# Centring a tile in the turn of its transposition, and TensorE's work in the feed-forward grouped by tile form

**Profiler page.** The page is one execution under the profiler, slowest core; times in us unless marked ns, Lnnn a source line. Parts: engine busy times, 40 slices in busy tenths (PEclk is TensorE's granted clock), DMA queues, the critical chain, the costliest instruction groups (busy, mean ns, idle before and its releaser), DMA issues. The chain is left out here.

```text
span 1718.2 us, 29319 instructions
## 1 busy us (share of the span) xinstructions
PE 1454.1 (85%) x9688; PEld 761.2 (44%) x9713; DVE 974.6 (57%) x2925; ACT 823.1 (48%) x1347; POOL 318.8 (19%) x322
## 2 busy tenths in 40 slices
PE   3645446979997799995999987999899899999998
PEld 1311114933336744442555554666466533333332
DVE  3231111178883378875667766998355555555554
ACT  1132221156761177775888855666333233333432
POOL 7777760000000000002000003232255100000000
PEclk9655556989998999996999987999899899999999
DMA  4798883200001200002000001111000000000000
GB/s 71 48 77 55 53 49 42 82 16 1 1 1 46 61 1 2 1 1 77 2 2 2 2 1 32 48 49 48 22 0 0 1 6 20 25 19 19 19 19 31
DMA packets 61344, 45.20 MB, mean 26 GB/s; under 512 B 10042, under 2 KB 54211, under 8 KB 61112
## 3 DMA queue, kind: packets, MB, share of 16 engines
q1 hardware_dynamic: 54840, 37.25, 12.3%
q0 software_dynamic: 6400, 6.57, 5.2%
HBM read 21.96 MB, written 6.81 MB: 17 GB/s over the span
## 5 line engine op out<-in xcount | busy, mean ns | idle before, releaser
L493 POOL DMA_INDIRECT e_rows<-in_item_emb_dram,e_ids x200 | 189.0, 945 | 63.3 <-issue 60.0
L812 ACT ACTIVATE f_g<-f_pf,gelu_b 128x400 f32<-128x400 f32 x256 | 139.1, 600 | 17.4 <-PE f_pf L756 15.4
L1657 DVE TENSOR_SCALAR x_hm<-x_pf,x_b 128x512 f32<-128x512 f32 x100 | 75.1, 751 | 117.7 <-PE x_pf L1560 117.7
L674 PE MATMUL c_po<-region,toep 100*100 (+3 forms) x1024 | 120.1, 278 | 16.6 <-PEq L95 7.8
L1616 ACT ACTIVATE x_hm<-x_pf,x_b 128x512 f32<-128x512 f32 x100 | 68.7, 687 | 129.9 <-PE x_pf L1560 129.9
L674 PEld LDWEIGHTS c_po<-region,toep 100*100 100x100 f32 (+1 forms) x1024 | 116.7, 175 | 20.0 <-issue 19.6
L541 PE MATMUL e_pz<-ident,e_rows 128*128 128x128 f32 x100 | 27.7, 433 | 110.9 <-DMA e_rows<-in_item_emb_dram,e_ids 110.8
L756 PE MATMUL f_pf<-f_z,d1c 64*64 64x400 f32 x1024 | 118.0, 534 | 0.0
L1560 PE MATMUL x_pf<-x_xn,x_w1c 64*128 64x512 f32 x400 | 113.8, 645 | 0.0
L858 DVE BATCH_NORM_STATS2 f_stats<-conv_out 100x6 f32<-100x64 f32 x512 | 108.6, 220 | 0.0
L1567 PE MATMUL x_po<-x_hm,x_w 128*64 128x512 f32 x400 | 106.9, 616 | 0.0
(11 more groups left out here) (256 smaller groups left out, 3139.4 us busy)
## 6 DMA issues: line engine op xcount, KB each, us to landing
toep<-lag_kernels SPq DMA_DIRECT2D x32, 314.1 KB
region<-e_x SPq DMA_DIRECT2D x100, 64.0 KB
out_dram<-x_outs SPq DMA_DIRECT2D x25, 256.0 KB, 2.0
r_wa<-expert_w SPq DMA_DIRECT2D x64, 64.5 KB, 1.8
r_wb<-expert_w SPq DMA_DIRECT2D x64, 64.5 KB, 1.8
e_rows<-in_item_emb_dram,e_ids POOLq DMA_INDIRECT x200
expert_w<-in_r_w_dram SPq DMA_DIRECT2D x1, 2193.0 KB, 7.8
e_dft<-in_dft_dram SPq DMA_DIRECT2D x1, 315.6 KB
```

The lines of the kernel that those rows point to most:

```text
L493: pool.indirect_dma_start(rows[:, t % SLOTS, q * HID:(q + 1) * HID], None, D["item_emb"], bass.IndirectOffsetOnAxis(ap=ids[:, token:token ...
L674: mm = pe.matmul(po[k][bank][0:NJ, (2 * po_par + ch) * NB:(2 * po_par + ch + 1) * NB], toep[0:rows, k, 2 * bank + ch, a:a + SEQ - 1:2], G. ...
L812: act.activation(g[:, n % 2, 2 * ck + par, :], pf[2 * ck + par][:, 0:COLS], ACT.Gelu, bias=G.gelu_b[:, layer, ck:ck + 1]).then_inc(gelu_do ...
L1657: dve.tensor_scalar(hm[:, 1, ck, :], pf[1][:, :], b1[:, ck:ck + 1], 0.0, ALU.add, ALU.max).then_inc(relu1, 1)
```

**Timings so far.**

| what | value |
|---|---|
| median of 3 runs | 1728.2 us (1721.74 to 1728.52) |
| profiled execution: its own time, its span | 1720.1 us, 1718.2 us |
| mean granted clock of TensorE over the span | 0.896 |
| busy: TensorE, VectorE, ScalarE, GpSimd | 85%, 57%, 48%, 19% |
| embedding, 0 to 275 us: e_z add on VectorE (L612), mean of one | 0.692 us |
| feed-forward of layer 0, 380 to 480 us: TensorE, VectorE, ScalarE busy, clock | 98.8, 88.6, 69.3 us, 1.00 |
| same stretch: records of the up projection (16 a tile) | 312, so 19.5 turns of 5.13 us |
| same stretch: VectorE idle before L872, waiting for f_square | 7.9 us, 0.4 us a turn |
| feed-forward of layer 1, 660 to 760 us: TensorE, VectorE, ScalarE busy, clock | 100.0, 83.1, 74.7 us, 1.00 |
| same stretch: f_z copy on ScalarE (L820), mean of one | 0.514 us |
| layer 1, one turn of TensorE from 702.33 us, start of a group to start of the next: keep, down, out, up, back, in, up | 0.86, 1.50, 0.49, 0.84, 0.47, 0.44, 0.84: 5.44 us |

**Task.**

```python
x = item_emb[input_ids] + pos_emb[None, :, :]      # (128, 200, 64), float32
x = _ln(x, ln0_w, ln0_b)
for l in range(L):                                 # L = 2
    f = jnp.fft.rfft(x, axis=1, norm='ortho')
    y = jnp.fft.irfft(f * w, n=seq_len, axis=1, norm='ortho')
    x = _ln(y + x, fln_w[l], fln_b[l])
    h = jax.nn.gelu(jnp.einsum('bsh,hf->bsf', x, d1_w[l]) + d1_b[l], approximate=False)   # 64 -> 256
    h = jnp.einsum('bsf,fh->bsh', h, d2_w[l]) + d2_b[l]                                   # 256 -> 64
    x = _ln(h + x, iln_w[l], iln_b[l])
```

**Patch.** In the embedding TensorE and VectorE treat centring, variance and normalisation of tile t in turn t, so that the turn of tile t is complete before TensorE waits for the rows of tile t+1; two pieces of preparation on VectorE move by one turn. In the feed-forward TensorE's turn becomes: in (s), back (s-3), keep (s-2), out (s-5, layer 1), down (s-2), both halves of up (s). ScalarE's turn becomes: z (s), square (s-3), stream (s-5, layer 1), c2 (s-2), both gelu pairs (s). VectorE's turn in the feed-forward stays. Products, shapes and buffers are the same.

```diff
--- before.py
+++ after.py
@@ -529,7 +529,7 @@
                               stop=True).then_inc(prep_made, 1)
 
                 def step(t, k):
-                    m = t - 1
+                    m = t
                     if t == PREP:
                         lags()
                     if t == PREP + 1:
@@ -547,7 +547,7 @@
                         pe.matmul(L.centered[:, :], G.center_m[:], z[:, :], start=True,
                                   stop=True).then_inc(L.centered_ready, 1)
                         pe_variance(pe, G, L, m)
-                run_unrolled(pe, NT, 1, step)
+                run_unrolled(pe, NT, 0, step)
                 ssm_on_tensor(pe)
 
             @block.scalar
@@ -621,9 +621,9 @@
                         lags()
                     if t == PREP + 1:
                         folds()
-                    if PREP + 4 <= t < PREP + 7:
-                        ssm_on_vector[t - PREP - 4]()
-                run_unrolled(dve, NT, 1, step)
+                    if PREP + 3 <= t < PREP + 6:
+                        ssm_on_vector[t - PREP - 3]()
+                run_unrolled(dve, NT, 0, step)
                 ssm_on_vector[3]()
 
 
@@ -759,7 +759,7 @@
                     mm.then_inc(up_made, 1)
 
                 def step(s, k):
-                    m, d, b, o = s - 1, s - 2, s - 3, s - 5
+                    d, b, o = s - 2, s - 3, s - 5
                     if exists(s, NT):
                         pe.wait_ge(scaled_ready, s + 1)
                         at_least(pe, z_ready, s)
@@ -769,20 +769,17 @@
                             mm = pe.transpose(pz[:, q * NJ:(q + 1) * NJ], scaled[:, k, q * PC:(q + 1) * PC],
                                               G.flip[:])
                         mm.then_inc(z_turned, 1)
-                    if exists(m, NT):
-                        pe.wait_ge(z_ready, m + 1)
-                        up(m, 0)
+                    if exists(b, NT):
+                        pe.wait_ge(c2_ready, b + 1)
+                        at_least(pe, back_done, b - 1)
+                        for q in range(SEQ_TILE):
+                            mm = pe.transpose(pback[1 - k][0:NJ, q * PC:(q + 1) * PC],
+                                              c2[:, 1 - k, q * NJ:(q + 1) * NJ], G.ident[:])
+                        mm.then_inc(back_turned, 1)
                     if exists(d, NT):
                         at_least(pe, c2_ready, d)
                         pe.matmul(pv[:, 0:COLS], G.keep[:, layer, :], z[:, d % 3, :], start=True, stop=False,
                                   skip_group_check=True)
-                        pe.wait_ge(gelu_done, 4 * d + 4)
-                        for ck in range(2):
-                            for par in range(2):
-                                mm = pe.matmul(pv[quad(par), 0:COLS], G.d2c[:, layer, ck, :],
-                                               g[:, k, 2 * ck + par, :], start=False, stop=(ck == 1),
-                                               skip_group_check=True)
-                        mm.then_inc(down_made, 1)
                     if last and exists(o, NT):
                         pe.wait_ge(back_done, o + 1)
                         at_least(pe, z_ready, min(s + 1, NT))
@@ -791,15 +788,18 @@
                             mm = pe.transpose(pz[:, q * NJ:(q + 1) * NJ], back_rows[:, 1 - k, q * PC:(q + 1) * PC],
                                               G.ident[0:NJ, 0:NJ])
                         mm.then_inc(out_turned, 1)
-                    if exists(m, NT):
-                        up(m, 1)
-                    if exists(b, NT):
-                        pe.wait_ge(c2_ready, b + 1)
-                        at_least(pe, back_done, b - 1)
-                        for q in range(SEQ_TILE):
-                            mm = pe.transpose(pback[1 - k][0:NJ, q * PC:(q + 1) * PC],
-                                              c2[:, 1 - k, q * NJ:(q + 1) * NJ], G.ident[:])
-                        mm.then_inc(back_turned, 1)
+                    if exists(d, NT):
+                        pe.wait_ge(gelu_done, 4 * d + 4)
+                        for ck in range(2):
+                            for par in range(2):
+                                mm = pe.matmul(pv[quad(par), 0:COLS], G.d2c[:, layer, ck, :],
+                                               g[:, k, 2 * ck + par, :], start=False, stop=(ck == 1),
+                                               skip_group_check=True)
+                        mm.then_inc(down_made, 1)
+                    if exists(s, NT):
+                        pe.wait_ge(z_ready, s + 1)
+                        up(s, 0)
+                        up(s, 1)
                 run_unrolled(pe, NT, 5 if last else 3, step)
 
             @block.scalar
@@ -813,29 +813,28 @@
                                        bias=G.gelu_b[:, layer, ck:ck + 1]).then_inc(gelu_done, 1)
 
                 def step(s, k):
-                    m, d, b, o = s - 1, s - 2, s - 3, s - 5
+                    d, b, o = s - 2, s - 3, s - 5
                     if exists(s, NT):
                         act.wait_ge(z_turned, s + 1)
                         at_least(act, down_made, s - 2)
                         act.activation(z[:, s % 3, :], pz[:, 0:COLS], ACT.Identity).then_inc(z_ready, 1)
-                    if exists(m, NT):
-                        gelu(m, 0)
+                    if exists(b, NT):
+                        act.wait_ge(back_turned, b + 1)
+                        at_least(act, back_done, b - 1)
+                        act.activation(square[:, 1 - k, :], pback[1 - k][0:NJ, :], ACT.Square).then_inc(square_ready, 1)
+                    if last and exists(o, NT):
+                        act.wait_ge(out_turned, o + 1)
+                        act.activation(G.t_flat[:, o * COLS:(o + 1) * COLS], pz[:, 0:COLS], ACT.Identity,
+                                       bias=G.vec[:, 8 + layer:9 + layer],
+                                       scale=G.out_scale[:, layer:layer + 1]).then_inc(out_ready, 1)
                     if exists(d, NT):
                         act.wait_ge(down_made, d + 1)
                         at_least(act, back_turned, d - 1)
                         act.activation(c2[:, k, :], pv[:, 0:COLS], ACT.Identity,
                                        bias=G.d2bc[:, layer:layer + 1]).then_inc(c2_ready, 1)
-                    if last and exists(o, NT):
-                        act.wait_ge(out_turned, o + 1)
-                        act.activation(G.t_flat[:, o * COLS:(o + 1) * COLS], pz[:, 0:COLS], ACT.Identity,
-                                       bias=G.vec[:, 8 + layer:9 + layer],
-                                       scale=G.out_scale[:, layer:layer + 1]).then_inc(out_ready, 1)
-                    if exists(m, NT):
-                        gelu(m, 1)
-                    if exists(b, NT):
-                        act.wait_ge(back_turned, b + 1)
-                        at_least(act, back_done, b - 1)
-                        act.activation(square[:, 1 - k, :], pback[1 - k][0:NJ, :], ACT.Square).then_inc(square_ready, 1)
+                    if exists(s, NT):
+                        gelu(s, 0)
+                        gelu(s, 1)
                 run_unrolled(act, NT, 5 if last else 3, step)
 
             @block.vector
```

**After the run.** Run time went down by 1.6%.

The changed kernel takes 1697.1 us (median of 4 runs, 1695.7 to 1701.2) against 1726.3 us (median of 4, 1721.7 to 1728.5): ratio 0.9838, 95% interval 0.981 to 0.9866.

A forecast was written before the change was run, and what follows sets the result against it. The prediction took late gathers to bound the embedding, TensorE both feed-forwards, with a new ring of waits in layer 1. Embedding 5.8, layer 0 10.6 and layer 1 1.5 sum to 18 us off 1728.2: 1710 us, range 1695 to 1722.

The forecast's parts named there:

- Fewer changes of tile form: Layer 0 feed-forward, TensorE: changes per turn go from five to three, about 0.16 us each, 0.33 us off a turn.
- the step that failed: Layer 0 feed-forward: TensorE is the limit at 5.13 us a turn, which becomes about 4.8 with two fewer form changes.
- Its figure for layer 0: Layer 0 feed-forward: two fewer form changes a turn over 32 tiles take off 10.6 us.
- VectorE's floor: Layer 0 feed-forward: VectorE needs 4.7 us a turn, 5.13 less 0.4 of waiting for the square.
- Embedding: forecast 5.8 us: End of the embedding: the last tile is centred near 260.05 instead of 265.86, 5.8 us off the path into convolution 0.
- the 1.5 us counted for it: Layer 1 feed-forward: 1.5 us gained, half of the 3 that overlap of activations may give.
- a ring of waits: Layer 1 feed-forward: up, both gelu pairs, z copy, transposition back to the stream, down; 5.48 us, turn as long as before.
- The opposite outcome: Both feed-forwards: ScalarE's ring and VectorE's buffers stretch turns 0.2 us, 12.8 in all, giving 1735 us; slower by over 0.5%: 0.04.

**Why the prediction was right, and which of its terms were off.**

The kernel became 1.6% faster, 1697.1 us instead of 1726.3. The forecast was faster, 1710 us within 1695 to 1722: direction and range held, the size was too small by 13 us. The main cause of the gain is layer 0's feed-forward, and in it the fewer changes of tile form. Its turn, from one keep (the product of the kept part of z) to the next, fell from 5.12 us on average (4.95 and 5.3 alternating) to 4.61 us, 14.9 us over its 31 distances. Two mechanisms share these, each shown by a run of its own: about 10.8 us come from the changes of form, 4.1 us from waits that ended. Its drain, the work behind the last keep, fell by 3.2 us.

**Fewer changes of tile form: forecast 0.33 us a turn, held.** In layer 0 TensorE changes its tile form, between full, column-halved and 64 x 64 products, five times a turn before and three times after. With down and up interleaved again in layer 0 of the changed kernel, five changes, nothing else new, the turn went from 4.61 to 4.92 us and the kernel from 1697.1 to 1705.7 us. In the kernel before with only the transposition back and ScalarE's square moved to the front of the turn, five changes as well, the turn was 4.96 us. So two changes cost 0.31 to 0.35 us, about 0.16 us each, the figure that the forecast had read from the distance of two weight loads. Layer 1 agrees: six changes went in turns of 5.44 us, four in 5.10. The Trainium skill says in "TensorEngine Tiling (Array Packing)", section "Tiling Modes", that a change of tiling mode drains the engine, and a change of tile within a mode does not; the traces agree as far as time shows it: two up groups one after the other take 1.51 us, two separated ones 0.84 each.

**Layer 0's waits on VectorE: the step that failed.** The forecast took 5.13 us as TensorE's own work and subtracted the 0.33 from it. TensorE's own work was 4.96; the other 0.16 were waits of 0.3 us in every second turn for `f_scaled`, which VectorE made late because the square of the finished tile came at the end of ScalarE's turn. They were in the trace before, 3.7 us in 100 us of layer 0 on the weight load of that transposition, and the forecast left them out. Its figure for layer 0, 10.6 us off the turns, was therefore short of the 14.9 measured. With only the transposition back and the square moved to the front of the turn and all form changes left in, every turn took 4.96 us, `f_scaled` was ready 3.8 us early, and the kernel took 1716.9 us instead of 1728.1. The forecast also set VectorE's floor at 4.7 us a turn; that was wrong, as VectorE ran turns of 4.61 us in the changed kernel, without a wait for the square, 96.3 us busy in 100. Whether it could go lower was not tried.

**Drains: not in the forecast.** At the end of each layer the transposition back of the last but one tile no longer stands behind the last down group. From the last keep to the next stage layer 0 took 13.56 us before and 10.35 after, layer 1 15.25 and 11.69. The run with only this group and its square moved had 9.94 and 11.64 us, so their early place alone does it. That is 6.8 us. The starts of the layers, up to the first keep, took 0.5 and 1.1 us longer in the changed kernel's profile, 9.49 and 9.65 us. No run ties that to the new order. With the same order up to the first keep, the run with the transposition to the stream behind down took 7.96 us in both layers, at a granted clock of 0.73 and 0.76 over the first 10 us, where the changed kernel had 0.53 and 0.50; and the run with only the embedding changed, so with the old order, took 9.54 us in layer 0, at 0.51.

**Embedding: forecast 5.8 us, held.** The last tile was centred 7.75 us behind the start of its transposition before, 1.89 us after. From that transposition to the first product of the convolution 25.5 us passed in four profiles with the old embedding and 19.1 to 19.2 us in four with the new one: 6.3 us. Up to the end of the last tile's last activation it is 15.4 us before and 9.6 after, so 5.8 us lie in the chain that the forecast names; what saves the other 0.5 us behind it is open. In the second profile of the kernel before, the last tile was centred 6.90 us behind its transposition and that chain took 13.8 us, yet the convolution began 25.6 us behind it as well: in that execution something else than this chain set the start. With this part alone the kernel took 1719.5 us against 1728.1, ratio 0.9959 (0.9943 to 0.9976).

**Layer 1: the turn held, the 1.5 us counted for it did not.** The forecast added up a ring of waits that the new order closes, 5.48 us, and counted 1.5 us for activations that overlap. The turn measured 5.47 us after 5.44 before, although TensorE had 0.4 us less to do, and the 31 distances together gave 0.2 us. The layer's 2.7 us come from its drain, 3.6 us, less its longer start, so that 1.5 and 2.7 lie close to each other is luck. In the ring the copy of z on ScalarE stands behind four gelus, these behind the up groups, the transposition back to the stream needs the copy, and down stands behind that transposition. The transposition's weight load began 0.07 us behind the end of that copy, and 0.49 us behind the result of VectorE that it also needs. With the transposition behind down the same products ran in turns of 5.10 us and the kernel in 1687.9 us, 9 us less than the changed kernel.

**The sum.** Embedding 6.3, layer 0 17.6, layer 1 2.7 us make 26.6 us, where the forecast's terms made 18: the waits of layer 0 (4.1 us) and the drains (6.8 us) were not in it. The interval of the ratio is 23 to 33 us, the median difference 29.2. Nothing in the traces ties the remaining 3 us to the change. The two profiles show the convolutions 2.2 and 1.9 us longer after the change, but the kernel before, profiled twice, had 67.0 and 70.2 us for the first of them, and the four profiles with the new embedding 68.6 to 69.2: no price of the change is shown in them. The opposite outcome, turns stretched by 0.2 us in both layers, did not come: layer 0's were shortened by 0.5 us and layer 1's grew by 0.03.

**What to carry to other kernels.**

When TensorE is full, count the changes of tile form in a turn and price them by the distance between equal groups in one form and in two. But read first, turn by turn and not as an average, whether the engine waits: here an alternation of long and short turns was a dependency, and moving the product that feeds it to the front of the turn ended it without touching any work. Before trusting a regrouping, add up each ring of waits that it closes; here a group that needed another engine's result of this turn did better behind the work that did not, even at the price of one more change of form (5.10 instead of 5.47 us).

**What the runs showed of the hardware.**

- A change of tile form cost TensorE about 0.16 us at the full granted clock (1.00, 2.4 GHz): 0.31 us for two in the run with interleaved halves, 0.35 us between 4.96 and 4.61 us.
- ScalarE took the next activation before the last had ended in the records: four gelus of 0.59 us each filled 1.92 us from the first one's start to the z copy. A ring of waits summed from durations would come out 0.4 us too long here.
- Outside the changed stages one kernel's executions differed by 6.7 us between two profiles, with granted clocks 0.04 lower in two stretches of 100 us. Here a difference of a few microseconds between two single profiles says nothing without the stage it lies in.
